# A two-layer decoder on one core: accumulating transposes for the scan sums, attention values by head pairs in column halves, rotary sums in transposes, and new orders of the streams

**Trace summary.** One profiled execution on the slowest core, in us unless ns is written; L12 is line 12 of the kernel. 1 busy time (PEld: TensorE's weight loads), 2 busy tenths in 40 slices (PEclk: granted clock), 3 DMA queues, 4 the chain that ended last, 5 costly groups with the idle time before them and its releaser, 6 DMA issues.

```text
span 1318.1 us, 16965 instructions
## 1 busy us (share of the span) xinstructions
PE 1170.0 (89%) x6026; PEld 905.1 (69%) x6026; DVE 1038.5 (79%) x1642; ACT 792.2 (60%) x1978; POOL 199.2 (15%) x258
## 2 busy tenths in 40 slices
PE   5786778988988999999998999999999899999984
PEld 3554545766867767877787777877776767677763
DVE  3999799899878997999869998897959994434215
ACT  4334545378637874686657864875577545646624
POOL 0100020111322212121212121111111211010002
PEclk7888879989999999999999999999999989999998
DMA  5611010223231343233322333322232311000211
GB/s 212 205 44 47 34 54 19 72 63 79 37 96 33 84 86 100 53 65 64 81 72 61 66 56 96 82 51 41 63 87 65 80 33 45 1 1 9 64 63 64
DMA packets 41190, 86.67 MB, mean 66 GB/s; under 512 B 3737, under 2 KB 14970, under 8 KB 40466
## 3 DMA queue, kind: packets, MB, share of 16 engines
q1 hardware_dynamic: 27282, 60.42, 14.4%
q0 software_dynamic: 13824, 25.17, 11.0%
HBM read 54.38 MB, written 6.04 MB: 46 GB/s over the span
## 4 chain that ended last, share of the span: by engine, by line
PE 55%; DVE 25%; ACT 10%; issue 5%; DMA 2%; POOL 2%; ACTq 0%; DVEq 0%; SPq 0%; POOLq 0%
PE bank L295 18%; DVE scans L555 7%; PE bank L510 5%; PE bank L1194 5%; PE bank L1174 4%; DVE scans L560 4%; DVE scans L551 3%; PE bank L906 3%; PE bank L1225 3%; PE bank L900 3%; PE bank L712 3%; ACT scans L531 2%; PE bank L1183 2%; DMA scans<-scans 2%; DVE conv L433 2%
## 5 line engine op out<-in xcount | busy, mean ns | idle before, releaser
L555 DVE TENSOR_TENSOR_SCAN scans<-scans 128x1024 f32<-128x1024 f32 x128 | 292.4, 2284 | 15.3 <-ACT scans L531 8.0
L531 ACT ACTIVATE scans<-dt,a_neg 128x255 f32<-128x255 f32 x512 | 220.7, 502 | 0.0
L510 PE MATMUL bank<-scans,ident 128*128 128x256 f32 x640 | 180.7, 418 | 29.1 <-DVE scans L560 20.2
L510 PEld LDWEIGHTS bank<-scans,ident 128*128 128x128 f32 x640 | 125.0, 206 | 67.2 <-DVE scans L560 26.3
L588 POOL DMA_DIRECT2D scans<-scans x96 | 84.5, 880 | 512.4 <-DVE scans L560 512.2
L560 DVE TENSOR_TENSOR scans<-scans,BC 128x1024 f32<-128x1024 f32 x128 | 155.8, 1217 | 1.3
L551 DVE TENSOR_TENSOR scans<-conv,BC 128x1024 f32<-128x1024 f32 x128 | 155.5, 1215 | 0.1
L1194 PEld LDWEIGHTS bank<-v,ya 128*128 128x128 f32 x1024 | 122.6, 192 | 21.5 <-issue 20.4
L1194 PE MATMUL bank<-v,ya 128*128 128x65 f32 x1024 | 128.5, 276 | 1.8 <-ACT yo L1257 1.6
L1265 ACT ACTIVATE ya<-bank,nmax 128x256 f32<-128x256 f32 x256 | 100.7, 482 | 43.7 <-DVE nmax L1332 43.5
L1332 DVE TENSOR_REDUCE nmax<-bank 128x2 f32<-128x512 f32 x128 | 82.0, 682 | 45.2 <-PE bank L1174 44.8
(11 more groups left out here) (264 smaller groups left out, 2063.8 us busy)
## 6 DMA issues: line engine op xcount, KB each, us to landing
BC<-xpj_scratch SPq DMA_DIRECT2D x31, 1024.0 KB, 5.9
scans<-scans POOLq DMA_DIRECT2D x96, 256.0 KB, 3.3
xin<-in_x SPq DMA_DIRECT2D x8, 256.0 KB, 2.8
conv<-in_x SPq DMA_DIRECT2D x8, 256.0 KB, 2.8
out<-scans SPq DMA_DIRECT2D x8, 256.0 KB, 2.1
kept_x<-x SPq DMA_DIRECT2D x7, 256.0 KB, 2.0
kept_w<-wa SPq DMA_DIRECT2D x7, 256.0 KB, 2.0
BC<-kept_w SPq DMA_DIRECT2D x1, 1792.0 KB, 9.8
```

What stands on the lines that cost most here:

```text
L510: last = pe.matmul(sums_of(c), ident[:, :], step_of(b, u)[:, i, :], start=False, stop=(h == UH - 1 and i == SUMMED[b] - 1), skip_group_che ...
L531: ins = act.activation(step[:, j, 1:S], dt[b % 2][:, c, 1:S], ACT.Exp, scale=a_neg[:, c, n:n + 1])
L555: dve.tensor_tensor_scan(flat(H[:, :, :]), flat(H[:, :, :]), flat(dBx), 0.0, ALU.mult, ALU.add).then_inc(s["a_scan"], 1)
```

**Timings so far.**

| what | value |
|---|---|
| time, median of three runs (lowest to highest) | 1320.05 us (1315.18 to 1323.99) |
| span of the profiled execution | 1318.1 us, 16965 instructions |
| PE, matmuls | 1170.0 us busy, 89% of the span, 6026 instructions |
| PEld, weight loads (beside the matmuls) | 905.1 us, 69% |
| DVE | 1038.5 us, 79%, 1642 instructions |
| ACT | 792.2 us, 60%, 1978 instructions |
| POOL | 199.2 us, 15% |
| the chain that ended last, by engine | PE 55%, DVE 25%, ACT 10%, issue 5% |

**Computes.**

```python
def _L0_attn_ref(x, ln_g, ln_b, W_in, conv_w, conv_b, W_xp, W_dt, b_dt, A_log, D, W_out):
    ...
    xz = xn @ W_in
    xh, z = jnp.split(xz, 2, axis=-1)
    ...
    xc = jax.nn.silu(jnp.moveaxis(conv, 1, 2))
    ...
    dA = jnp.exp(dt[..., None] * A)
    dBx = dt[..., None] * Bm[:, :, None, :] * xc[..., None]
    def step(h, inp):
        dAt, dBxt, Ct = inp
        h = dAt * h + dBxt
        y = jnp.einsum('bdn,bn->bd', h, Ct)
        return (h, y)
    ...
    y = jnp.moveaxis(ys, 0, 1) + xc * D
    out = y * jax.nn.silu(z) @ W_out
    return out + residual

def _L1_attn_ref(x, Wq, Wk, Wv, Wo, qA, qB, kA, kB, vA, vB, oA, oB):
    ...
        q = _rope(q, cos_h, sin_h)
        k = _rope(k, cos_h, sin_h)
        rep = NQ // NKV
        k = jnp.repeat(k, rep, axis=1)
        v = jnp.repeat(v, rep, axis=1)
        attn = jax.nn.softmax(jnp.einsum('bhqd,bhkd->bhqk', q, k) * ATTN_SCALE, axis=-1)
        out = jnp.einsum('bhqk,bhkd->bhqd', attn, v)
        out = out.transpose(0, 2, 1, 3).reshape(b, s, NQ * HD)
        return _lora_proj(out, Wo, oA, oB)

x = _layernorm(x + _L0_attn_ref(x, ...), axis=-1)
x = _layernorm(x + _L0_xattn_ref(x, ctx_768, ...), axis=-1)
x = _layernorm(x + _L0_ffn_ref(x, ...), axis=-1)
x = _layernorm(x + _L1_attn_ref(x, ...), axis=-1)
x = _layernorm(x + _L1_xattn_ref(x, ctx_768, ...), axis=-1)
x = _layernorm(x + _L1_ffn_ref(x, ...), axis=-1)
```

**Change tried.**

1. The scan's products are added by transposes that accumulate in PSUM, with the product as the loaded weights and the identity as the moving data, two 128-column transposes for each 256-column matmul of before. The sums, the gate and the projection of z are then in token rows; after the gate four transposes for each half of the tokens and a copy by ScalarE bring the data back for the output projection.
2. The products with B have two buffers, and VectorE makes the product of unit u+1 between the scan and the product with C of unit u. The gate is a stream of its own, G.
3. The attention values are computed transposed, for two heads at once, one in each half of PSUM's partitions (the columns of the array). The sums of the exponentials come from ScalarE's exponential itself, their reciprocals are spread to rows by a matmul with the identity, ScalarE copies these rows, and VectorE multiplies. The transposes of the result and ScalarE's scaling fall away. The values are a stream of their own, V.
4. The sum of the two rotary products is made by the transpose, two accumulating transposes instead of an addition on VectorE and one transpose.
5. In the cosine attention a row of reciprocal norms is made by transposing a broadcast column and no more by a matmul with a diagonal.
6. All the order strings are new.

```diff
--- before.py
+++ after.py
...
-        dBx = scans[:, 3 * HN:4 * HN, :]
+        dBx = [scans[:, 3 * HN:4 * HN, :], sb("dBx_odd", [P, HN, S])[:, :, :]]
...
-        def sums_of(c):
-            return SA[c // 2][:, (c % 2) * S:(c % 2) * S + S]
-
-
-        SUM_OF = [s["a_sum_0"], s["a_sum_1"], s["a_sum_2"]]
-        ADDED = [NU * b + u for b in range(NB) for u in range(NU) if SUMMED[b] < HN]
+        def sums_of(c, t):
+            return SA[t][:, c * P:(c + 1) * P]
+
+        def gates_of(b, t):
+            return flat(zg[b % 2][:, 2 * t:2 * t + 2, :])
...
-            for c in range(EC):
-                last = pe.matmul(sums_of(c), skips[:, c, :], xc[:, c, :], start=(c % 2 == 0), stop=False, skip_group_check=True)
+            for t in range(T):
+                for c in range(EC):
+                    last = pe.matmul(sums_of(c, t), xc[:, c, t * P:(t + 1) * P], skips[:, c, :], start=(c == 0), stop=False,
+                                     skip_group_check=True)
...
                 for i in range(SUMMED[b]):
-                    last = pe.matmul(sums_of(c), ident[:, :], step_of(b, u)[:, i, :], start=False, stop=(h == UH - 1 and i == SUMMED[b] - 1),
-                                     skip_group_check=True)
+                    for t in range(T):
+                        last = pe.matmul(sums_of(c, t), step_of(b, u)[:, i, t * P:(t + 1) * P], ident[:, :], is_transpose=True, start=False,
+                                         stop=(h == UH - 1 and i == SUMMED[b] - 1), skip_group_check=True)
...
-            pe.wait_ge(*of("a_gated", b))
+
+        def gate_pe(pe, b):
+            for t in range(T):
+                pe.wait_ge(*of("a_gated", b, t + 1))
+                for c in range(EC):
+                    last = pe.transpose(sums_of(c, t), gates_of(b, t)[:, c * P:(c + 1) * P], ident[:, :])
+                last.then_inc(s["a_out_ps"], 1)
+                yield
             if b == 0:
                 pe.wait_ge(s["loads_first"], N_FIRST)
             for t in range(T):
-                last = mm(pe, SA[t][:, 0:D], [(zg[b % 2][:, c, t * P:(t + 1) * P], w_out[:, c, :]) for c in range(EC)])
+                pe.wait_ge(*of("a_kept", b, t + 1))
+                last = mm(pe, SA[t][:, 0:D], [(gates_of(b, t)[:, c * P:(c + 1) * P], w_out[:, c, :]) for c in range(EC)])
                 last.then_inc(s["a_out_ps"], 1)
                 yield
...
+
+        def gate_act(act, b):
+            for t in range(T):
+                act.wait_ge(*of("a_out_ps", b, t + 1))
+                act.activation(gates_of(b, t), SA[t][:, :], ACT.Copy).then_inc(s["a_kept"], 1)
+                yield
...
-        def scan_dve(dve, own, b):
...
+        def scan_dve(dve, b):
+            def weighed_input(u):
...
-                dve.tensor_tensor(dBx, conv[b % 2][:, c:c + 1, :].to_broadcast([P, HN, S]), Bh, ALU.mult).then_inc(s["a_dBx"], 1)
-                yield
+                Bh = BC[:, h % 2, 0, :].rearrange("p (n s) -> p n s", n=HN)
+                dve.tensor_tensor(dBx[u % 2], conv[b % 2][:, c:c + 1, :].to_broadcast([P, HN, S]), Bh, ALU.mult).then_inc(s["a_dBx"], 1)
+
+            dve.wait_ge(*of("a_dtx", b))
+            weighed_input(0)
+            yield
+            for u, (h, c) in enumerate(UNITS):
+                H, Ch = flat(step_of(b, u)), BC[:, h % 2, 1, :]
                 dve.wait_ge(*of("a_dBx", b, u + 1))
                 dve.wait_ge(*of("a_dA", b, 2 * u + 2))
-                dve.tensor_tensor_scan(flat(H[:, :, :]), flat(H[:, :, :]), flat(dBx), 0.0, ALU.mult, ALU.add).then_inc(s["a_scan"], 1)
-                yield
+                dve.tensor_tensor_scan(H, H, flat(dBx[u % 2]), 0.0, ALU.mult, ALU.add).then_inc(s["a_scan"], 1)
+                yield
+                if u < NU - 1:
+                    weighed_input(u + 1)
+                    yield
...
-                dve.tensor_tensor(flat(H[:, :, :]), flat(H[:, :, :]), Ch, ALU.mult).then_inc(s["a_hC"], 1)
-                yield
-                if u == NU - 2:
-                    dve.wait_ge(*of("a_y_ps", b, NU - 2))
-                    dve.wait_ge(*of("a_silu_z", b))
-                    z = flat(zg[b % 2][:, 0:2, :])
-                    dve.tensor_tensor(z, SA[0][:, :], z, ALU.mult).then_inc(s["a_gated"], 1)
-                    yield
+                dve.tensor_tensor(H, H, Ch, ALU.mult).then_inc(s["a_hC"], 1)
+                yield
...
+        def gate_dve(dve, own, b):
             dve.wait_ge(*of("a_y_ps", b))
-            z = flat(zg[b % 2][:, 2:4, :])
-            dve.tensor_tensor(z, SA[1][:, :], z, ALU.mult).then_inc(s["a_gated"], 1)
-            yield
+            dve.wait_ge(*of("a_silu_z", b))
+            for t in range(T):
+                dve.tensor_tensor(gates_of(b, t), SA[t][:, :], gates_of(b, t), ALU.mult).then_inc(s["a_gated"], 1)
...
-            pe.wait_ge(*of("b_diag", b))
-            mm(pe, w1[:, S:2 * S], [(ones[:, :], b_diag[:, :, :].rearrange("p a b -> p (a b)"))]).then_inc(s["b_row_ps"], 1)
+            pe.wait_ge(*of("b_rn", b, 1))
+            for t in range(T):
+                last = pe.transpose(w1[:, S + t * P:S + (t + 1) * P], rn[:, 2 + t:3 + t].to_broadcast([P, P]), ident[:, :])
+            last.then_inc(s["b_row_ps"], 1)
             yield
...
+
+            def turned_sum(o, parts):
+                for i, x in enumerate(parts):
+                    last = pe.matmul(o, x, ident[:, :], is_transpose=True, start=(i == 0), stop=(i == len(parts) - 1), skip_group_check=True)
+                return last
...
-                        last = pe.transpose([y1, y0][i][:, j * S + t * P:j * S + (t + 1) * P], keys[:, t, g * HD:(g + 2) * HD], ident[:, :])
+                        last = turned_sum([y1, y0][i][:, j * S + t * P:j * S + (t + 1) * P],
+                                          [rot_k[:, part, t, g * HD:(g + 2) * HD] for part in range(2)])
...
-                    last = pe.transpose([y1, y0][(n - 1) % 2][:, f * P:(f + 1) * P], queries[n % 2][:, f * P:(f + 1) * P], ident[:, :])
+                    last = turned_sum([y1, y0][(n - 1) % 2][:, f * P:(f + 1) * P], [rot[n % 2][:, part, f * P:(f + 1) * P] for part in range(2)])
                 last.then_inc(s["t_qT_ps"], 1)
...
-            def values(h):
-                g = h // GH
-                pe.wait_ge(*of("t_pT", b, h + 1))
...
+        def v_pe(pe, b):
+            def values(p):
+                g = 2 * p // GH
+                pe.wait_ge(*of("t_rs", b, p + 1))
+                if p:
+                    pe.wait_ge(*of("t_o", b, p))
                 for t in range(T):
-                    o = (t * 2 + h % 2) * (HD + 1)
-                    for k in range(2):
-                        last = pe.matmul(y2[:, o:o + HD + 1], pT[:, h % 2, k, t * P:(t + 1) * P], v1[:, k, g, :], start=(k == 0), stop=(k == 1))
+                    for i in range(2):
+                        last = pe.matmul(y2[i * HD:(i + 1) * HD, S + t * P:S + (t + 1) * P], rs[:, p % 2, t, i:i + 1].to_broadcast([P, HD]),
+                                         ident[:, :], start=True, stop=True, tile_position=(0, i * HD))
+                pe.wait_ge(*of("t_pT", b, 2 * p + 2))
+                for k in range(2):
+                    for i in range(2):
+                        last = pe.matmul(y2[i * HD:(i + 1) * HD, 0:S], v1[:, k, g, :], pT[:, i, k, :], start=(k == 0), stop=(k == 1),
+                                         tile_position=(0, i * HD))
                 last.then_inc(s["t_o_ps"], 1)
...
-            pe.wait_ge(*of("t_o", b))
-            for j in range(4):
-                if j >= 2:
-                    pe.wait_ge(*of("t_oT", b, j - 1))
-                for i in range(2):
-                    c = 2 * j + i
-                    for t in range(T):
-                        last = pe.transpose(YB[j % 2][:, i * S + t * P:i * S + (t + 1) * P],
-                                            ob[:, t, 2 * c:2 * c + 2, :].rearrange("p a b -> p (a b)"), ident[:, :])
-                last.then_inc(s["t_oT_ps"], 1)
-                yield
...
                 for c in range(8):
-                    last = pe.matmul([y2, y1][t][:, 0:D], oT[:, c, t * P:(t + 1) * P], w_ao[:, c, :], start=(c == 0), stop=(c == 7))
+                    if t == 0:
+                        pe.wait_ge(*of("t_o", b, c + 1))
+                    last = pe.matmul([y1, y2][t][:, 0:D], oT[:, c, t * P:(t + 1) * P], w_ao[:, c, :], start=(c == 0), stop=(c == 7))
...
-            def weigh(p):
-                act.wait_ge(*of("t_rs", b, p + 1))
-                o = y2[:, 0:4 * (HD + 1)].rearrange("p (t h d) -> p t h d", t=T, h=2)
-                for t in range(T):
-                    for i in range(2):
-                        act.activation(ob[:, t, 2 * p + i, :], o[:, t, i, 0:HD], ACT.Copy, scale=rs[:, p % 2, t, i:i + 1]).then_inc(s["t_o"], 1)
...
-                        act.activation(pe_[:, h % 2, t, :], YB[h % 2][:, t * S:(t + 1) * S], ACT.Exp, bias=nmax[:, h % 4, t:t + 1]).then_inc(s["t_p"], 1)
```

(111 more changed lines are left out.)

127 lines of the change are left out of this document (57 added, 70 removed).

**Predicted.** The prediction took VectorE's unchanged 1038 us to become the harder bound. TensorE's terms netted 30 to 70 us less, of which about 55 us would come out, giving 1264 us, range 1222 to 1308.

**After the run.** Run time went down by 3.7%.

The changed kernel takes 1271.99 us, median of four runs (1269.03 to 1272.38). Beside it the kernel before took 1320.4 us (1315.18 to 1323.99). The ratio is 0.963, with a 95% interval of 0.960 to 0.966, so the change takes 48 us away. The prediction was 1264 us, between 1222 and 1308.

What follows compares the result with a forecast made beforehand.

Steps and rivals of the forecast that it cites:

- The step on the scan sums: Scan sums on TensorE: 640 matmuls of 0.22 us become 1280 transposes of 0.107 us, saving nothing.
- The step on the values: Attention values: 16 matmuls per pair of heads, 1.9 us, become eight, about 0.7 or 1.3 us; 38 to 77 us saved.
- The column halves do work together: Attention values: if column halves work together as row halves do, a pair takes about 0.7 us, otherwise 1.3.
- The skip products: Scan on TensorE: the skip products save 7 us, offsetting the 64 transposes back.
- The rotary transposes: Rotary sums on TensorE: 192 more transposes add 20 us.
- the result's: Attention result on TensorE: 128 transposes go, saving 14 us.
- the gate's: After the gate on TensorE: 64 transposes back cost 7 us.
- TensorE's total: All changed work on TensorE: net 30 to 70 us less.
- How much of TensorE's saving comes out: Whole kernel: most of TensorE's saving, about 55 us, comes out with the new orders.
- VectorE becomes the harder bound: Whole kernel: VectorE's 1038 us stay unchanged, rotary sums going and value and key products coming, and become the harder bound.
- ScalarE loses 50 us: ScalarE's work: it loses some 50 us but doesn't bind.
- the second product buffer gives nothing: Scan products with B: the second buffer hides waits that hardly exist.

**Why the prediction was right in its sum and wrong in its terms.**

**The main cause.** The 48 us come from TensorE doing less: it is busy 1103.8 us and no more 1170.0, and it idles only 17 us more. Two parts carry it. With the scan sums made by ordinary matmuls instead of transposes, and nothing else changed, the kernel took 1302.7 us, 32 us more, for 68 us of TensorE. With the attention values made as before, by eight matmuls for a pair of heads with ScalarE's scalings and the results (all but the last pair of each batch) turned back, it took 1326.4 us, 55 us more, for 46 us of TensorE. Moving the rotary sums back to VectorE cost 13 us. With all three undone together the changed kernel took 1362.5 us, 89 us more. So the three parts are worth 89 us in the changed kernel, and all the rest of the change (orders, streams, the gate's transposes, the sums of the exponentials on ScalarE) takes about 40 us of that back.

**The step on the scan sums failed.** It said that 640 matmuls become 1280 transposes and that nothing is saved. It took the trace's records for the program's matmuls. 320 matmuls of 256 columns leave 640 records, two each, and they became 640 transposes, which leave 640, one each. For one unit with two products that is 1.03 us by two matmuls of 256 columns in the old kernel, 1.06 us by four ordinary matmuls of 128 columns, and 0.60 us by four transposes. The group fell from 180.7 to 105.3 us, 75 us where the sum had nothing. The Trainium skill says of the transpose mode of trn2, in "TensorE: Matmul & The Clock Gate", section Terms, that it is four times faster for FP32. The trace agrees that it is faster but shows a factor of two: from the start of a unit's sums to the start of the next matmul it is 0.44 us by transposes and 0.89 us by ordinary matmuls.

**The step on the values failed in size, for the same reason.** It forecast 38 to 77 us for the values. The column halves do work together as forecast: eight records of 256 columns on column halves take 1.03 us, about as much as eight of the score matmuls on row halves (1.13 us), while sixteen on the full array took 3.62. The halves as such are also what the Trainium skill describes in "TensorEngine Tiling (Array Packing)", section Tiling Modes, as two tiles of 128 by 64. But the forecast took four matmuls for four records, and they are eight. A pair of heads takes 1.5 us in the timeline where 0.7 was forecast and 1.9 stood before, and the group fell by 18.3 us. The skip products (the added product of the scan's input with D), forecast to save 7 us, saved nothing for the same reason (15.5 against 16.1 us). The rotary transposes (20 forecast, 22 measured), the result's (14 and 17) and the gate's (7 and 9) were near.

**That TensorE's total came out right was luck.** Two errors of opposite sign, 75 us too little for the scan sums and about 40 too much for the values, nearly cancel. The groups that the change touches lost about 80 us together, above the forecast 30 to 70. TensorE's busy time fell by 66.2 because the rest of its work took about 14 us more; one untouched group went from 62.0 to 67.2 us. The mean granted clock was 0.935 against 0.953 in the old kernel. The prediction had no term for the clock. With the scan sums by ordinary matmuls the clock was 0.948 and TensorE's other groups took 7 us less than in the changed kernel.

**How much of TensorE's saving comes out was near, and depends on the place.** 49 of 66 us came out in the span, where 55 were forecast. Of the scan sums' 68 us only 32 come out, in part because TensorE also waits there for the products: from the old kernel to the new one the waits before the sums rose from 29.1 to 45.0 us, those ended by VectorE from 20.2 to 29.4 and those ended by the adding DMA from 8.5 to 15.6. Making the matmuls that spread the reciprocals to rows twice gave TensorE 23.6 us and the span 16.5 us more. Undoing the values cost more than their TensorE time. Turning the results back is 20 of those 55 us: without it the kernel with the old values took 1304.2 us. VectorE's wait for the scores rose from 38.1 to 76.3 us with the old values, but it stayed at 72.7 without the turning, so that wait alone doesn't set the price. ScalarE's load explains little: padding it by 28.7 us cost 6, in proportion 10 for the 48 us that the old values add. That the rest of the excess is the longer trip from engine to engine for each pair is argued and not shown.

**That VectorE becomes the harder bound was half right.** Moving 27.4 us to VectorE and 14.1 off TensorE cost 13 us, so VectorE's time counts. But every added piece of TensorE's work cost time as well, and taking 17.8 us off VectorE in the run with the old values bought nothing that could be seen. Neither engine is the bound alone. VectorE's own time, forecast unchanged at 1038 us, was 1025.4; where the 13 us went wasn't traced. That ScalarE loses 50 us was off, it lost 29: the forecast had no term for reading the sums of the exponentials, 256 instructions and 53.0 us, part of it overlapped. That the second product buffer gives nothing was right: with one buffer the kernel took 1274.5 us.

**The new orders were taken for granted.** With the three old parts, the new orders and streams took 1362.5 us, 3.0% more than the old kernel. That includes the gate's 64 transposes and the exponentials' sums, and TensorE is busy 26 us more in it than in the old kernel, so it isn't a test of the orders alone; with the old work no gain from them is seen. And the new scan sums in the old orders, their blocks left unturned, took 1311.3 us, only 10 us less, though TensorE's sums shrank by 70.6; in the new orders about the same difference of TensorE's work is worth 32 us. That the new orders fit the new work better is the reading nearest to these runs, but no other orders were tried, neither for the new sums in the old streams nor for the old work in the new ones.

**What to carry to other kernels.**

Before a count in a trace is used as a number of matmuls, compare it with the number in the program: here fp32 matmuls leave two records and transposes one, and that factor was 75 us in one term of the sum. A total that comes out right doesn't prove its terms. Sums and moves through the identity matrix are worth having in transpose mode, and two heads of 64 features side by side in column halves save the turning of the result as well. In a kernel whose engines play fixed orders, a shorter operation in the old order may show only a small part of its gain, here 10 us where it was worth 32 in the new order; judge it with an order made for it, and look whether the engine waits at that place anyway.

**What the runs showed of the hardware beyond that.**

The granted clock of TensorE in the first 200 us went with the transpose mode in both pairs of kernels. At 100 to 200 us it was 0.81 with ordinary matmuls in the old kernel and 0.71 with transposes; it was 0.86 with ordinary matmuls in the new kernel and 0.79 with transposes. These are means over stretches that mix the two levels of 1.2 and 2.4 GHz. Over whole executions the mean was 0.949 to 0.960 in 19 runs of the old kernel and 0.922 to 0.937 in ten with only its scan sums made by transposes; it was 0.931 to 0.937 in four runs of the new kernel and 0.948 to 0.956 in four with only its scan sums made by ordinary matmuls. Over the first 200 us the projection matmuls of the scan layer took 471 ns on the mean in the old kernel and 517 ns once the sums were transposes. The Trainium skill states in "TensorE: Matmul & The Clock Gate", section "Part 4: PE-mode transpose", that transposes don't count as busy in the same way for the clock. The runs agree with that, but don't prove it, since TensorE also had less to do in those stretches: 65.4 us against 71.5 in the old kernel, 73.6 against 79.9 in the new one.
